# Recommender tower on one core: the layers of a batch tile placed later in the engines' order, their staging transfers shared between SP and ScalarE, one transfer for the gather ids, and the last block's reads split

## The chip, the cores and the metric

The kernel runs on 1 core of one Trainium2 chip. The metric is the device time of one execution in microseconds. The kernel before took 122.29 us, the median of 3 runs (120.83 to 123.03).

## The reference

A batch of 512 samples, each with one dense vector of 128 numbers and 26 table rows of 128 numbers. All pairwise dot products of the 27 vectors go, with the dense vector itself, through a three-layer network. Cut to what matters:

```python
e = jnp.stack([tbl_0[ids[:, 0]], ..., tbl_25[ids[:, 25]]], axis=1)        # (512, 26, 128)
sd = jnp.einsum('bfd,bd->bf', e, dense)                                    # 26 per sample
ss = jnp.einsum('bfd,bgd->bfg', e, e)
pairs = ss[:, iu, ju]                                                      # 325 per sample, iu < ju
h = jnp.concatenate([dense, sd, pairs, dense], axis=1)                     # 607 columns
h = jnp.maximum(h @ W_top1 + b_top1, 0.0)                                  # 512
h = jnp.maximum(h @ W_top2 + b_top2, 0.0)                                  # 256
y = h @ W_top3                                                             # (512, 1)
```

All data is float32. Eight tables (1000 or 1250 rows each) are called hot, the other 18 cold.

## The kernel before, in words

Every engine's program is written out by hand, in its own function (`sp`, `pool`, `pe`, `dve`, `act` in `build`), and the engines meet only through semaphores. An engine takes its instructions strictly in the order written, so a wait of one instruction holds back all that stand behind it.

**Hot tables.** Each hot table is read whole into SBUF by SP. TensorE (PE) spreads the ids over the partitions (`spread_ids`, L329), VectorE (DVE, L531) and ScalarE (ACT, L664, L672) make one-hot matrices from them, and PE picks the rows by matmuls against the table, split into a rounded part `table_hi` (ACT, L644) and a rest `table_lo` (DVE, L540): `pick`, L345. This takes the first 56 us.

**Cold tables.** POOL first adds `gidx` and `bases` to `gids` (L308; two transfers that ACT starts, L630 and L631), then issues 72 indirect DMAs (L316), each of which gathers 128 rows. They are grouped into 25 transpose groups (TG 0 to 24) of 1, 3 or 4 gathers; the pattern is 1, 4, 4 for each 64 samples, and the last are TG 20 (gathers 60 to 63, counted from 1), TG 21 (gather 64), TG 22 (65 to 68), TG 23 (69 to 71) and TG 24 (72). PE transposes a group when its rows have landed (`transposes`, L371), and the groups with even number are copied into the array `vecs` by DVE (L556), those with odd number by ACT (L653): `place`.

**Blocks.** The batch is cut into 16 blocks of 32 samples, four to a tile of 128. `gram(b)` (PE, L387) makes all dot products of block b in one of four PSUM banks; a bank is free again when DVE and ACT have read it. `read_block(b)` (DVE L591, ACT L708, two copies each) writes them to `staging`.

**Folding.** The dot products of a tile lie in `staging` with 27 partitions, and the first layer wants them as rows over 128 partitions. `fold(t)` (SP, L261) does this with ten SBUF to SBUF DMAs, one for each entry of `BANDS`, once the four blocks of tile t are in `staging`. For the last tile (3) only the first two blocks go this way; the last two are moved by PE with matmuls against a selection matrix (`move`, L404) and read back by DVE (`read_moved`, L597).

**Layers.** `layer_1_dense(t)` (L415) and `layer_1(t)` (L422, waits for the ten DMAs of the fold) make the first layer in four column chunks, of which ACT reads two (`read_h1`, L692) and DVE two (L571). `layer_2(t)` (L434) makes two chunks, of which DVE reads one (L576) and ACT the other (`read_h2`, L697). `layer_3(t)` (L442) makes the result, which DVE reads (`read_y`, L581). In the kernel before the layers of tile t stand behind block 4t + 6 (layer 1), 4t + 7 (layer 2) and 4t + 8 (layer 3); those of tiles 2 and 3 are written out behind the loop. There PE's order is: TG 21 and 22, layer 1 of tile 2, gram 14, TG 23, layer 2, move(14), the first six of eight sample groups of gram 15, TG 24, layer 3 of tile 2, the last two groups of gram 15, the dense part of tile 3, move(15), and layers 1, 2 and 3 of tile 3.

The loop over the blocks transposes one group ahead, which sets the place of each wait for gathered rows:

```python
            for b in range(BLOCKS - 2):
                while done <= tg_of(min(b + 1, BLOCKS - 3)):
                    transposes(done)
                    done += 1
                gram(b, 0, GROUPS, tg_of(b))
```

So TG 18 and 19 stand ahead of gram 11 and TG 20 ahead of gram 12, in both kernels. A gather waits until the row tile it overwrites, 19 gathers back, has been transposed.

## Time and profile before

| what | value |
|---|---|
| median of 3 runs | 122.29 us (120.83 to 123.03) |
| the profiled execution | 121.3 us, its span in the trace 119.5 us |
| PE busy / DVE / ACT / POOL | 101.3 / 70.9 / 58.2 / 73.6 us |
| granted TensorE clock, mean | 0.986 |

Times in the trace are microseconds from the start of the span. 1.8 us of the execution lie outside the span. Register, branch, semaphore and DMA-issuing instructions count as busy on no engine; the latter stand as SPq, ACTq and POOLq. A float32 matmul shows as two records, so that L387 x32 is the 16 matmuls of one block. A row's duration holds the drain of its last matmul, so the length of a step of PE is read from its start to the start of the next step.

### The profile page before, as it was taken

What the parts mean: (1) busy time and instruction counts of PE and PEld (TensorE: products, weight loads), DVE (VectorE), ACT (ScalarE), POOL (GpSimd) and SP (SyncE); (2) the same over time, 40 slices, a digit from 0 to 9 for tenths busy, and PEclk for the clock granted to TensorE, in tenths of its full rate; (3) what the DMA queues carried; (4) which work ended last, traced back from release to release, by engine and by line L of the source; (5) the groups of instructions that cost most, each with busy time, mean ns of one, the idle gap of its engine ahead of it and who ended that gap; (6) DMA issues with size and microseconds to landing.
All of it is one profiled execution on the core that took longest, in us unless ns stands there. A gap on an engine that the chain in (4) does not pass through costs nothing.

```text
span 119.5 us, 2694 instructions
## 1 busy us (share of the span) xinstructions
PE 101.3 (85%) x1070; PEld 79.6 (67%) x1070; DVE 70.9 (59%) x129; ACT 58.2 (49%) x110; POOL 73.6 (62%) x81
## 2 busy tenths in 40 slices
PE   4999959999999989497999069999499955999972
PEld 4667625767456656285998069979399745997960
DVE  4579899999999999982584001465023640424030
ACT  4897581969867998403666002446024320422201
POOL 2186877777777777777776777767777774000000
PEclk9999999999999999999999968999999999999999
DMA  2989966295979311211223321232212323100000
GB/s 77 283 193 262 270 196 177 58 285 137 262 213 263 87 44 47 59 51 44 49 70 90 80 52 48 67 84 76 66 44 71 88 65 75 23 7 5 0 0 3
DMA packets 6798, 12.15 MB, mean 102 GB/s; under 512 B 3068, under 2 KB 3985, under 8 KB 6786
## 3 DMA queue, kind: packets, MB, share of 16 engines
q1 hardware_dynamic: 4194, 7.19, 22.2%
q0 software_dynamic: 2304, 4.72, 15.5%
q8 instruction: 8, 0.13, 0.5%
q10 hardware_dynamic: 288, 0.07, 0.3%
q14 instruction: 4, 0.03, 0.1%
HBM read 11.30 MB, written 0.00 MB: 95 GB/s over the span
## 4 chain that ended last, share of the span: by engine, by line
PE 50%; DVE 18%; SPq 16%; issue 6%; DMA 5%; ACT 2%; POOL 1%; POOLq 0%; DVEq 0%
PE ps_gram L345 17%; SPq L261 16%; DVE one_hot L531 10%; PE ps_gram L387 7%; PE ps_act L422 6%; DMA dots<-staging 5%; PE ps_dve L422 5%; DVE table_lo L540 4%; PE ps_tp L334 3%; PE ps_tp L371 3%; DVE staging L591 2%; ACT vecs L648 2%; PE ps_dve L434 2%; PE ps_gram L329 2%; PE ps_act L434 2%
## 5 line engine op out<-in xcount | busy, mean ns | idle before, releaser
L316 POOL DMA_INDIRECT rows<-in_cold,gids x72 | 72.4, 1006 | 22.0 <-issue 20.1
L531 DVE TENSOR_SCALAR one_hot<-ps_gram,row_id 125x512 fp32r<-125x512 f32 x51 | 34.3, 742 | 1.5 <-PE ps_act L329 1.5
L345 PE MATMUL ps_gram<-one_hot,table_hi 125*128 125x512 f32 x68 | 28.8, 444 | 1.5 <-DVE one_hot L531 1.5
L345 PE MATMUL ps_gram<-one_hot,table_lo 125*128 125x512 f32 x68 | 26.7, 412 | 0.0
L345 PEld LDWEIGHTS ps_gram<-one_hot,table_hi 125*128 125x128 f32 x68 | 12.8, 198 | 8.7 <-DVE one_hot L531 6.6
L387 PE MATMUL ps_gram<-vecs 128*59 128x52 f32 x512 | 16.6, 219 | 0.7 <-ACT vecs L648 0.7
L387 PEld LDWEIGHTS ps_gram<-vecs 128*59 128x59 f32 x512 | 14.9, 134 | 2.9 <-issue 1.6
L708 ACT COPY staging<-ps_gram 27x208 f32<-27x208 f32 x32 | 10.4, 326 | 12.0 <-PE ps_gram L387 11.4
L591 DVE COPY staging<-ps_gram 27x208 f32<-27x208 f32 x32 | 11.7, 364 | 7.2 <-PE ps_gram L387 5.6
L648 ACT COPY vecs<-ps_gram 128x512 f32<-128x512 f32 x8 | 8.6, 1070 | 14.9 <-PE ps_gram L345 14.9
L345 PEld LDWEIGHTS ps_gram<-one_hot,table_lo 125*128 125x128 f32 x68 | 13.3, 198 | 3.0 <-DVE table_lo L540 0.8
L571 DVE TENSOR_SCALAR h<-ps_dve,b 128x128 f32<-128x128 f32 x8 | 2.4, 346 | 21.5 <-PE ps_dve L422 21.5
L371 PE MATMUL ps_tp<-ident,rows 128*128 128x128 f32 x72 | 12.1, 283 | 3.5 <-ACT vecs L653 1.7
L422 PE MATMUL ps_act<-dots,w_dots 128*128 128x128 f32 x48 | 7.7, 321 | 7.7 <-DMA dots<-staging 7.3
L371 PEld LDWEIGHTS ps_tp<-ident,rows 128*128 128x128 f32 x72 | 8.0, 140 | 6.9 <-issue 4.8
L422 PEld LDWEIGHTS ps_act<-dots,w_dots 128*128 128x128 f32 x48 | 6.9, 226 | 8.4 <-DMA dots<-staging 7.9
L692 ACT ACTIVATE h<-ps_act,b 128x128 f32<-128x128 f32 x8 | 2.5, 364 | 19.6 <-PE ps_act L422 19.6
L556 DVE COPY vecs<-ps_tp 128x512 f32<-128x512 f32 (+1 forms) x13 | 7.0, 535 | 7.1 <-PE ps_tp L371 7.1
L540 DVE TENSOR_TENSOR table_lo<-table,table_hi 125x1024 fp32r<-125x1024 f32 (+1 forms) x8 | 10.3, 1284 | 0.7 <-ACT table_hi L644 0.7
L672 ACT ACTIVATE one_hot<-staging 125x512 fp32r<-125x512 f32 x17 | 9.7, 626 | 0.0
L644 ACT CAST table_hi<-table 125x1024 fp32r<-125x1024 f32 (+1 forms) x8 | 8.8, 1104 | 0.5 <-DMA table<-in_tbl 0.5
L653 ACT COPY vecs<-ps_tp 128x512 f32<-128x512 f32 (+2 forms) x12 | 6.0, 499 | 2.8 <-PE ps_tp L371 2.6
(49 smaller groups left out, 87.9 us busy)
## 6 DMA issues: line engine op xcount, KB each, us to landing
table<-in_tbl SPq DMA_DIRECT2D x6, 448.0 KB
rows<-in_cold,gids POOLq DMA_INDIRECT x72, 2.7
table<-in_tbl SPq DMA_DIRECT2D x2, 560.0 KB
w_dots<-in_w_dots SPq DMA_DIRECT2D x3, 256.0 KB, 4.4
w_dense<-in_w_dense SPq DMA_DIRECT2D x1, 512.0 KB, 5.7
w<-in_W_top SPq DMA_DIRECT2D x1, 512.0 KB
table<-in_tbl SPq DMA_DIRECT2D x6, 52.0 KB
dense<-in_r_dense_features SPq DMA_DIRECT2D x1, 256.0 KB, 5.7
```

Of the source, the lines that this page charges most:

```text
L261: sp.dma_start(dots[at:at + h, t % 2, 0:steps, c0:c1], staging[a0:a0 + h, t % 2, b0:b0 + steps, c0:c1]).then_inc(s_dots[t], 16)
L316: pool.indirect_dma_start(out=rows[:, g % ROW_RING, :], out_offset=None, in_=ins["cold"], in_offset=bass.IndirectOffsetOnAxis(ap=gids[:, g ...
L345: return pe.matmul(ps_pick[:, i % 2, :], part[0:KP, i % HL_RING, k * D:(k + 1) * D], one_hot[0:KP, (hot_first(i) + k) % HOT_RING, :], star ...
L371: last = pe.transpose(ps_tp[j % 2][:, k * P:(k + 1) * P], rows[:, (TG_FIRST[j] + k) % ROW_RING, :], ident[:, :])
L387: last = pe.matmul(ps_gram[at:at + USED, b % GRAM_RING, g * COLS:(g + 1) * COLS], vecs[:, p0 * PITCH:p0 * PITCH + USED], places[:, p0:p0 + ...
L422: last = pe.matmul(ps_h1[o], w1_dots[:, j, o * P:(o + 1) * P], dots[:, t % 2, j, :], start=False, stop=(j == BAND_STEPS - 1), skip_group_c ...
L531: nc.vector.tensor_scalar(one_hot[0:KP, c % HOT_RING, :], ps_ids_dve[i % 2][0:KP, :], row_id[kt][0:KP, k:k + 1], None, ALU.is_equal).then_ ...
L540: nc.vector.tensor_sub(table_lo[0:KP, i % HL_RING, 0:n], table[0:KP, i % RAW_RING, 0:n], table_hi[0:KP, i % HL_RING, 0:n].bitcast(F32)).th ...
L591: last = nc.vector.tensor_copy(dst, src)
L648: nc.scalar.copy(places[:, :, 1 + i], ps_pick[:, i % 2, :]).then_inc(s_pick_placed, 1)
L672: nc.scalar.activation(one_hot[0:KP, c % HOT_RING, :], distance[0:KP, n, :], ACT.Relu, bias=1.0, scale=-1.0).then_inc(s_hot_act, 1)
L708: last = nc.scalar.copy(dst, src)
```

## The change

The change does five things. (1) The layers of tiles 0 and 1 stand behind later blocks: layer 1 of tile 0 behind gram 9 instead of 6, of tile 1 behind gram 12 instead of 10, and so on by three tables; layer 3 of tile 1 goes behind TG 22, and layer 1 of tile 2 behind gram 14 instead of ahead of it. (2) The ten DMAs of a fold are split: SP issues those of bands 0, 2, 4, 6 and 8, ACT those of bands 1, 3, 5, 7 and 9, right behind its `read_block` of the last block concerned. (3) `gidx` and `bases` become one array and one transfer, begun first of all by SP; `hot_ids` goes to ACT. (4) Block 15 is read in two parts, the first six sample groups as soon as they are there and the last two, which now go to another PSUM bank, behind them. (5) Layer 2 of the last tile goes over its inputs chunk by chunk, into the two banks of the transposes, so that it starts with the two chunks that ACT has read.

```diff
+LAST_BANK, MOVED_BANK = 1, 0
+LAYER_1 = {9: 0, 12: 1}
+LAYER_2 = {10: 0, 13: 1}
+LAYER_3 = {11: 0}
+
+FIRST_GROUPS = GROUPS - P // WIDE // QUADS
...
+        last_ps_h2 = [ps_tp[0][:, 0:P], ps_tp[1][:, 0:P]]
...
-        def moved(b):
-            return ps_gram[:, b % 2, 0:BAND_STEPS * BLOCK].rearrange("r (j c) -> r j c", j=BAND_STEPS)
+        def moved():
+            return ps_gram[:, MOVED_BANK, 0:BAND_STEPS * BLOCK].rearrange("r (j c) -> r j c", j=BAND_STEPS)
+
+        def fold(queue, t, first):
+
+            columns = slice(0, P if t < LAST else BY_DMA)
+            for (a0, h, b0, at), steps in list(zip(BANDS, BAND_DEPTH))[first::2]:
+                queue.dma_start(dots[at:at + h, t % 2, 0:steps, columns],
+                                staging[a0:a0 + h, t % 2, b0:b0 + steps, columns]).then_inc(s_dots[t], 16)
+
+        def fold_after(t):
+
+            return (t + 1) * PER_TILE if t < LAST else t * PER_TILE + BY_DMA // BLOCK
...
-            sp.dma_start(hot_ids[:, :], ins["hot_ids"]).then_inc(s_hot_ids, 16)
+            sp.dma_start(gidx[:, :, :], ins["gidx"]).then_inc(s_gidx, 16)
...
-                blocks = (t + 1) * PER_TILE if t < LAST else t * PER_TILE + BY_DMA // BLOCK
-                sp.wait_ge(s_diag_dve, blocks)
-                sp.wait_ge(s_diag_act, blocks)
-                fold(t, 0, P if t < LAST else BY_DMA)
+                sp.wait_ge(s_diag_dve, fold_after(t))
+                sp.wait_ge(s_diag_act, fold_after(t))
+                fold(sp, t, 0)
...
-            pool.wait_ge(s_gidx, 32)
-            nc.gpsimd.tensor_tensor(gids[:, :], gidx[:, :], bases[:, :], ALU.add).then_inc(s_gids, 1)
+            pool.wait_ge(s_gidx, 16)
+            nc.gpsimd.tensor_tensor(gids[:, :], gidx[:, 0, :], gidx[:, 1, :], ALU.add).then_inc(s_gids, 1)
...
+            def last_layer_2():
+
+                for c in range(OC1):
+                    if c < 2:
+                        pe.wait_ge(s_h1_done_act, 2 * LAST + c + 1)
+                    else:
+                        pe.wait_ge(s_h1_done_dve, 2 * LAST + c - 1)
+                    for o in range(OC2):
+                        last = pe.matmul(last_ps_h2[o], w2[:, c, o * P:(o + 1) * P], h1[:, c, :],
+                                         start=(c == 0), stop=(c == OC1 - 1))
+                        if c == OC1 - 1:
+                            last.then_inc(s_h2, 1)
...
+            layer_3(LAST - 2)
+            gram(b, 0, GROUPS, TGS - 3)
             layer_1_dense(LAST - 1)
             layer_1(LAST - 1)
-            gram(b, 0, GROUPS, TGS - 3)
             transposes(TGS - 2)
             layer_2(LAST - 1)
...
-            gram(b + 1, 0, GROUPS - 2, TGS - 2)
+            gram(b + 1, 0, FIRST_GROUPS, TGS - 2)
             transposes(TGS - 1)
             layer_3(LAST - 1)
-            gram(b + 1, GROUPS - 2, GROUPS, TGS - 1)
+            gram(b + 1, FIRST_GROUPS, GROUPS, TGS - 1, bank=LAST_BANK)
...
-            act.dma_start(gidx[:, :], ins["gidx"]).then_inc(s_gidx, 16)
-            act.dma_start(bases[:, :], ins["bases"]).then_inc(s_gidx, 16)
+            act.dma_start(hot_ids[:, :], ins["hot_ids"]).then_inc(s_hot_ids, 16)
...
+                read_block(b)
                 t = b // PER_TILE
-                read_block(b)
-                if b % PER_TILE == 2 and t >= 1:
-                    read_h1(t - 1)
-                if b % PER_TILE == 3 and t >= 1:
-                    read_h2(t - 1)
+                if b + 1 == fold_after(t):
+                    if t >= 2:
+
+                        act.wait_ge(s_h1_dve, t - 1)
+                    act.wait_ge(s_diag_dve, b + 1)
+                    act.wait_ge(s_diag_act, b + 1)
+                    if t == 0:
+                        act.wait_ge(s_step_zero, 1)
+                    fold(act, t, 1)
+                if b in LAYER_1:
+                    read_h1(LAYER_1[b])
+                if b in LAYER_2:
+                    read_h2(LAYER_2[b])
```

**PE around block 12.** Ahead of TG 20 and behind it, before: L371 are transposes, L387 a block's gram, L415 and L422 layer 1, L434 layer 2, L442 layer 3. The first row is TG 18 and 19.

```order
L371 MATMUL ps_tp<-ident,rows 128x128 x5
L387 MATMUL ps_gram<-vecs 59x52 x16
L434 MATMUL ps_dve<-h,w 128x128 x4
L434 MATMUL ps_act<-h,w 128x128 x4
L371 MATMUL ps_tp<-ident,rows 128x128 x4
L387 MATMUL ps_gram<-vecs 59x52 x16
L442 MATMUL ps_dve<-h,w 1x128 x2
L387 MATMUL ps_gram<-vecs 59x52 x16
L371 MATMUL ps_tp<-ident,rows 128x128 x5
L415 MATMUL ps_act<-dense_t,w_dense 128x128 x2
L415 MATMUL ps_dve<-dense_t,w_dense 128x128 x2
```

And after, from the same TG 18 and 19 (L384 are the transposes, L400 the gram, L431 and L438 layer 1, L450 layer 2, L471 layer 3):

```order
L384 MATMUL ps_tp<-ident,rows 128x128 x5
L400 MATMUL ps_gram<-vecs 59x52 x16
L471 MATMUL ps_dve<-h,w 1x128 x2
L384 MATMUL ps_tp<-ident,rows 128x128 x4
L400 MATMUL ps_gram<-vecs 59x52 x16
L431 MATMUL ps_act<-dense_t,w_dense 128x128 x2
L431 MATMUL ps_dve<-dense_t,w_dense 128x128 x2
L438 MATMUL ps_act<-dots,w_dots 128x128 x6
L438 MATMUL ps_dve<-dots,w_dots 128x128 x6
L400 MATMUL ps_gram<-vecs 59x52 x16
L450 MATMUL ps_dve<-h,w 128x128 x4
L450 MATMUL ps_act<-h,w 128x128 x4
```

Layer 1 of tile 1, which was done before TG 18 and 19, now stands between gram 12 and gram 13, behind TG 20; layer 2 of tile 1 stands behind gram 13.

**ScalarE around block 13.** Before: L708 are the reads of a block, L697 the read of layer 2, L653 a placed group. The first two rows read block 13.

```order
L708 COPY staging<-ps_gram 27x26x8 [waits s_gram]
L708 COPY staging<-ps_gram 27x26x8
L653 COPY vecs<-ps_tp 128x64x2 [waits s_tp]
L692 ACTIVATE h<-ps_act,b 128x128 [waits s_h1_act]
L692 ACTIVATE h<-ps_act,b 128x128
L708 COPY staging<-ps_gram 27x26x8 [waits s_gram]
```

After, from the same read of block 13 (L744; L259 is the fold, L733 the read of layer 2, L689 a placed group):

```order
L744 COPY staging<-ps_gram 27x26x8 [waits s_gram]
L744 COPY staging<-ps_gram 27x26x8
L259 DMA dots<-staging 23x3x64 [waits s_diag_act,s_diag_dve,s_h1_dve]
L259 DMA dots<-staging 18x3x64
L259 DMA dots<-staging 8x3x64
L259 DMA dots<-staging 14x3x64
L259 DMA dots<-staging 1x2x64
L733 ACTIVATE h<-ps_act,b 128x128 [waits s_h2]
L689 COPY vecs<-ps_tp 128x64x2 [waits s_tp]
L744 COPY staging<-ps_gram 27x26x8 [waits s_gram]
```

Five DMAs of the last fold now stand ahead of the read of tile 1's layer 2 and of the placing of TG 21.

## Rows read from the trace of the kernel before

**Rows 1.** The page: the chain that ended last, by line

```profile
PE ps_gram L345 17%; SPq L261 16%; DVE one_hot L531 10%; PE ps_gram L387 7%; PE ps_act L422 6%; DMA dots<-staging 5%; PE ps_dve L422 5%; DVE table_lo L540 4%; PE ps_tp L334 3%; PE ps_tp L371 3%; DVE staging L591 2%; ACT vecs L648 2%; PE ps_dve L434 2%; PE ps_gram L329 2%; PE ps_act L434 2%
```

**Rows 2.** Timeline of POOL: start us, us, what, [idle before <-releaser]

```profile
5.63 0.34 POOL L308 TENSOR_TENSOR gids<-gidx,bases 128x72 int32<-128x72 int32 x1 [4.16 <-DMA bases<-in_bases]
6.26 1.10 POOL L316 DMA_INDIRECT rows<-in_cold,gids  x1 [0.30 <-POOL gids L308]
7.67 1.31 POOL L316 DMA_INDIRECT rows<-in_cold,gids  x1 [0.30 <-issue]
...
85.62 0.95 POOL L316 DMA_INDIRECT rows<-in_cold,gids  x1 [0.30 <-issue]
...
94.38 0.95 POOL L316 DMA_INDIRECT rows<-in_cold,gids  x1 [0.30 <-issue]
```

**Rows 3.** DMA issues: KB each, median us from issue to landing; and ACT's queue

```profile
gidx<-in_gidx ACTq DMA_DIRECT2D x1, 36.0 KB, 1.9
bases<-in_bases ACTq DMA_DIRECT2D x1, 36.0 KB, 4.4
0.74 0.38 ACTq L630 DMA_DIRECT2D gidx<-in_gidx  x1
1.15 0.46 ACTq L631 DMA_DIRECT2D bases<-in_bases  x1
```

**Rows 4.** Timeline of DVE, the first rest of a table

```profile
6.93 1.23 DVE L540 TENSOR_TENSOR table_lo<-table,table_hi 125x1024 fp32r<-125x1024 f32 x1 [0.67 <-ACT table_hi L644]
```

**Rows 5.** Timeline of SP's queue: the ten DMAs of the folds of tiles 2 and 3

```profile
91.25 7.36 SPq L261 DMA_DIRECT2D dots<-staging  x10
98.72 8.12 SPq L261 DMA_DIRECT2D dots<-staging  x10
```

**Rows 6.** Timeline of PE from TG 20 to the end of layer 2 of tile 2

```profile
92.22 0.60 PE L371 MATMUL ps_tp<-ident,rows 128*128 128x128 f32 x4
92.75 1.07 PE L387 MATMUL ps_gram<-vecs 128*59 128x52 f32 x32
93.75 0.60 PE L442 MATMUL ps_dve<-h,w 128*1 128x128 f32 x4
...
96.97 0.65 PE L371 MATMUL ps_tp<-ident,rows 128*128 128x128 f32 x4 [1.36 <-DMA rows<-in_cold,gids]
...
99.83 1.60 PE L422 MATMUL ps_act<-dots,w_dots 128*128 128x128 f32 x12 [1.31 <-DMA dots<-staging]
...
102.70 1.08 PE L387 MATMUL ps_gram<-vecs 128*59 128x52 f32 x32
...
104.09 1.06 PE L434 MATMUL ps_dve<-h,w 128*128 128x128 f32 x8
...
105.97 0.69 PE L404 MATMUL ps_gram<-staging,select 27*32 27x32 f32 x54
```

**Rows 7.** Timeline of all engines, from the dense part of tile 3 to the end

```profile
108.62 0.71 PE L415 MATMUL ps_act<-dense_t,w_dense 128*128 128x128 f32 x4
...
109.71 0.69 PE L404 MATMUL ps_gram<-staging,select 27*32 27x32 f32 x54
...
113.77 0.61 DVE L571 TENSOR_SCALAR h<-ps_dve,b 128x128 f32<-128x128 f32 x2 [3.04 <-PE ps_dve L422]
114.53 1.13 PE L434 MATMUL ps_dve<-h,w 128*128 128x128 f32 x8 [0.79 <-DVE h L571]
...
116.59 0.37 ACT L697 ACTIVATE h<-ps_act,b 128x128 f32<-128x128 f32 x1 [3.53 <-PE ps_act L434]
```

**Rows 8.** Timeline of DVE, the reads of block 13

```profile
95.40 0.74 DVE L591 COPY staging<-ps_gram 27x208 f32<-27x208 f32 x2 [0.31 <-PE ps_gram L387]
```

**Rows 9.** A PE row of tile 0, then windows: busy by engine, PEclk, DMA, GB/s

```profile
69.89 2.93 PE L422 MATMUL ps_act<-dots,w_dots 128*128 128x128 f32 x12 [4.26 <-DMA dots<-staging]
68.00:71.00 3.00, 1.11 (x5) 1.11 (x6) 0.00 (x0) 0.00 (x0) 2.29 (x3) 0.74 0.22 52
...
83.00:86.00 3.00, 1.22 (x11) 1.03 (x9) 0.73 (x2) 0.65 (x2) 2.27 (x3) 1.00 0.21 52
```

More of the change, by code:

```diff
@@ L124, in sem @@
             return ctx.enter_context(nc.semaphore(name))
-        gidx = sb("gidx", [P, GATHERS], I32)
-        bases = sb("bases", [P, GATHERS], I32)
+        gidx = sb("gidx", [P, 2, GATHERS], I32)
         gids = sb("gids", [P, GATHERS], I32)
@@ L256, in load_table @@
                 sp.dma_start(dst[KP_A:KP], whole[KP_A:KP]).then_inc(s_table[i], 16)
-            def fold(t, c0, c1):
-                for (a0, h, b0, at), steps in zip(BANDS, BAND_DEPTH):
-                    sp.dma_start(dots[at:at + h, t % 2, 0:steps, c0:c1],
-                                 staging[a0:a0 + h, t % 2, b0:b0 + steps, c0:c1]).then_inc(s_dots[t], 16)
-            sp.dma_start(hot_ids[:, :], ins["hot_ids"]).then_inc(s_hot_ids, 16)
+            sp.dma_start(gidx[:, :, :], ins["gidx"]).then_inc(s_gidx, 16)
             load_table(0)
@@ L373, in transposes, with gram @@
                 last.then_inc(s_tp, 1)
-            def gram(b, g0, g1, need):
+            def gram(b, g0, g1, need, bank=None):
                 pe.wait_ge(s_placed_dve, need // 2 + 1)
@@ L386, in gram @@
                         at = h * PAIR_PLACES * PITCH
-                        last = pe.matmul(ps_gram[at:at + USED, b % GRAM_RING, g * COLS:(g + 1) * COLS],
+                        last = pe.matmul(ps_gram[at:at + USED, b % GRAM_RING if bank is None else bank,
+                                                 g * COLS:(g + 1) * COLS],
                                          vecs[:, p0 * PITCH:p0 * PITCH + USED],
                                          places[:, p0:p0 + PAIR_PLACES, 0:FIELDS], start=True, stop=True)
-                if g1 == GROUPS:
-                    last.then_inc(s_gram, 1)
+                last.then_inc(s_gram, 1)
             def move(b):
-                pe.wait_ge(s_diag_dve, b + 1)
-                pe.wait_ge(s_diag_act, b + 1)
+                pe.wait_ge(s_diag_dve, b + 1 if b < BLOCKS - 1 else b + 2)
+                pe.wait_ge(s_diag_act, b + 1 if b < BLOCKS - 1 else b + 2)
+                if b == BLOCKS - 1:
+                    pe.wait_ge(s_moved_read, 1)
                 c0 = b % PER_TILE * BLOCK
@@ L504, in _ @@
             layer_1(LAST)
-            layer_2(LAST)
+            last_layer_2()
             layer_3(LAST)
@@ L589, in read_block, with read_last_groups @@
                 for s in (0, 1):
-                    dst, src = diag(b, s)
+                    dst, src = diag(b, s, 0, GROUPS if b < BLOCKS - 1 else FIRST_GROUPS)
+                    last = nc.vector.tensor_copy(dst, src)
+                last.then_inc(s_diag_dve, 1)
+            def read_last_groups():
+                dve.wait_ge(s_gram, BLOCKS + 1)
+                for s in (0, 1):
+                    dst, src = diag(BLOCKS - 1, s, FIRST_GROUPS, GROUPS)
                     last = nc.vector.tensor_copy(dst, src)
@@ L696, in read_h2 @@
                 act.wait_ge(s_h2, 2 * t + 2)
-                nc.scalar.activation(h2[:, 1, :], ps_h2[1], ACT.Relu,
+                nc.scalar.activation(h2[:, 1, :], (ps_h2 if t < LAST else last_ps_h2)[1], ACT.Relu,
                                      bias=b2[:, 1:2]).then_inc(s_h2_done_act, 1)
@@ L706, in read_block, with read_last_groups @@
                 for s in (2, 3):
-                    dst, src = diag(b, s)
+                    dst, src = diag(b, s, 0, GROUPS if b < BLOCKS - 1 else FIRST_GROUPS)
+                    last = nc.scalar.copy(dst, src)
+                last.then_inc(s_diag_act, 1)
+            def read_last_groups():
+                act.wait_ge(s_gram, BLOCKS + 1)
+                for s in (2, 3):
+                    dst, src = diag(BLOCKS - 1, s, FIRST_GROUPS, GROUPS)
                     last = nc.scalar.copy(dst, src)
@@ L714, in _ @@
                     done += 1
+                read_block(b)
                 t = b // PER_TILE
-                read_block(b)
-                if b % PER_TILE == 2 and t >= 1:
-                    read_h1(t - 1)
-                if b % PER_TILE == 3 and t >= 1:
-                    read_h2(t - 1)
+                if b + 1 == fold_after(t):
[6 more added lines that the diff above has]
+                    fold(act, t, 1)
+                if b in LAYER_1:
+                    read_h1(LAYER_1[b])
+                if b in LAYER_2:
+                    read_h2(LAYER_2[b])
             b = BLOCKS - 2
@@ L756, in by_gather @@
         return np.ascontiguousarray(np.concatenate([rest, wide], axis=1).reshape(GATHERS, P).T)
-    arrays["gidx"] = by_gather(cold)
-    arrays["bases"] = by_gather(base)
+    arrays["gidx"] = np.ascontiguousarray(np.stack([by_gather(cold), by_gather(base)], axis=1))
     w1 = np.asarray(inputs["W_top1"])
```

54 lines of the change are left out of this document (28 added, 26 removed).

## The prediction

> **What bounds the kernel now.** I read the chain that ended last first. The reader is to see that from the end of the table phase (56 us) on it runs through SP's ten fold issues (16% of the span, [rows 1]), the landing of their data (5%) and PE's layers. SP needs 7.36 us to issue a fold, 0.74 us for each DMA, and 8.12 us for the last one, 0.81 each [rows 5]. So the folds look like the bound. The timeline of POOL says that this is half of the truth. It never rests: a gather starts every 1.25 us (0.95 and a gap of 0.30) from 6.26 us on, so the rows of a group can't be there before their gather, however early PE is free. From the start of a group's last gather to its transposes, where PE waited for nothing else, it takes 96.97 - 94.38 = 2.59 us [rows 2, 6]. TG 20, whose last gather (the 63rd) starts two gathers or 2.50 us behind the 61st at 85.62, lands at 88.12 + 2.59 = 90.71 us, and TG 22 at 96.97. Before the change PE had done layer 1 of tile 1 by then. After TG 22 it lost only 1.31 us more to the fold of tile 2 [rows 6], and from there to the end it is PE bound, with short reads of DVE and ACT between its steps.
>
> The question is therefore what PE still has to do when TG 20 lands, and whether anything else holds it.
>
> **The gathers start earlier.** The add of the ids waited 4.16 us for `bases`, which took 4.4 us to land behind the tables' first transfers; `gidx`, begun first, took 1.9 [rows 2, 3]. The single transfer is begun at 0.74 us, ahead of the tables in SP's own queue. With 1.9 to 2.5 us it lands at 2.6 to 3.3, and the add (0.34) and two gaps lead to a first gather near 3.4 us, 2.8 us earlier. What arrives at the end is less. The gather that started at 7.67 us, while DVE worked on `table_lo` (6.93 to 8.16), ended 0.82 us after it, 1.31 us instead of 0.95, and the next one started 0.30 later, at 9.28 [rows 2, 4]. Counted from 3.4 us the gathers start at 3.4, 4.8, 6.1 and 7.3: the fourth falls into the same `table_lo` and ends with the same delay, and the fifth starts at 9.28, where the third stood. From there each gather has the place of the one two before it: 2.50 us earlier, and that for any first gather between 3.0 and 4.1 us.
>
> The Trainium skill weighs here against the trace (SBUF — State Buffer, Who interferes with whom): a DVE instruction with two SBUF inputs contends with GpSimd's reads only, and descriptor generation, by an inference of the page, needs the write interface. By that the gathers would run free and keep 2.8 us. The rows above speak against it.
>
> So the 63rd gather lands at 90.71 - 2.50 = 88.21 us. Against that stands one cost: two more gathers now fall into the time in which table 0 lands, and no row shows what that costs. They bring 128 KB, a quarter of the table's bytes; I take 0.2 us (0 to 0.4) by which the table phase, and with it the gathers' places, come later.
>
> **The path from TG 20 on.** PE's order now has TG 20, gram 12, layer 1 of tile 1, gram 13, layer 2 of tile 1, TG 21 and 22. With the lengths of [rows 6], start to next start: transposes 0.53, gram 1.00, layer 1 2.87, layer 2 1.88; the dense part is 1.09 [rows 7]; layer 3 is 0.53, its record of 0.60 less the drain of 0.07 by which a gram's record exceeds its step. Gram 13 ends at 88.21 + 0.53 + 1.00 + 1.09 + 2.87 + 1.00 = 94.70.
>
> Is PE ready at 88.21? Ahead of it stand TG 18 and 19 (four gathers before, so at 83.2), gram 11 and layer 3 of tile 0: it is done at 85.3 and idles 2.9 us. The earlier moves (layer 1 of tile 0 to gram 9, the first two folds on ACT, which hold its reads for 3.8 us each and so PE at TG 11) all end in idle time before TG 19: they cost nothing. Without that cover each would cost its 4 us.
>
> Then comes what I think decides. ACT reads block 13 (0.11 us behind gram 13 and 0.74 for the slower DVE read it waits for, [rows 8]), and from 95.6 us issues its five DMAs of the last fold. At the mean of the two folds shown, (7.36 + 8.12) / 20 = 0.77 us each, it is busy until 99.4. Behind them, in ACT's order, stand the read of layer 2 of tile 1 (0.37, as in [rows 7]) and the placing of TG 21. Layer 3 of tile 1 waits for the one, gram 14 for the other. PE has finished layer 2 at 96.6 and TG 22 at 97.2, and stands until about 99.9. Then: layer 3 0.53, gram 14 1.00, dense part 1.09, layer 1 of tile 2 2.87: 105.4. Layer 2 waits for DVE's read of layer 1; as at the end, where DVE started it at 113.77 and layer 2 came at 114.53, I take 0.78 with the step to DVE [rows 7]. Layer 2 of tile 2 starts at 106.2, and it started at 104.09 [rows 6]: **+2.1 us**. Without ACT's five issues layer 3 would start at 97.2 and gram 14, once DVE has placed TG 22, at 98.1; layer 2 of tile 2 would start at 98.1 + 1.00 + 1.09 + 2.87 + 0.78 = 103.9, -0.2 us.
>
> **The end.** From layer 2 of tile 2 on both kernels do the same work in nearly the same order. The last block's split: DVE's first part, six eighths of 0.74 us, now stands ahead of its placing of TG 24, and may hold it: +0.1 (0 to 0.4). What it shortens, the read behind the last two groups, is hidden anyway, since PE makes the dense part from 108.62 to 109.71 meanwhile [rows 7]: if the dense part were not there, it would gain 0.5. Layer 2 by chunks: PE waited 0.78 us for DVE's read of chunks 2 and 3. Now it starts with ACT's chunks, four matmuls or 0.9 us of work, while DVE reads. Both outputs then end together, and ACT's read, which started at 116.59, starts 0.8 us earlier: **-0.8** (-0.9 to 0).
>
> The sum: +2.1 + 0.1 - 0.8 + 0.2 = **+1.6 us**. The span goes from 119.5 to 121.1, the profiled execution from 121.3 to 122.9. The median of the runs, 122.29, lies 1.0 above the profiled execution and would go to 123.9. I give the middle, 123.4 us. A measurement of this kernel can tell about 2%, 2.4 us, from no change, so this counts as within 2%.
>
> **What an issue costs on ACT is the unknown.** The trace shows no fold from ACT. Its two issues took 0.38 and 0.46 us [rows 3], but these are plain loads of 128 rows; SP's folds took 0.77. I take SP's, the same transfers, as the nearest row. The ends are 0.46 (then ACT is free at 98.1 and the sum is about +0.3) and twice 0.77, below.
>
> **Rivals.**
> - *It pays.* ACT's issues are cheap, or its order doesn't hold PE. Then the sum is between -0.2 + 0.1 - 0.8 + 0.2 = -0.7 and +0.3, at the first 121.1 us by the same middle (121.8 + 0.0 - 0.7). For it: ACT has 7 us less of SP's queue to wait for in the middle. Against: the order of ACT's instructions is plain. Chance 0.22.
> - *The two queues take turns.* SP and ACT now issue their folds in the same moment. If one shared unit makes the descriptors, ACT's five last as long as all ten did, 7.7 us: it is free at 103.3, 3.8 us later, and the time is 123.4 + 3.8 = 127.2. From 50% of sharing on, it costs over 1.9 us more. For it: ACT's second issue, beside a table issue of SP, took 0.08 more than its first [rows 3]. Against: 0.08 is little. Chance 0.13.
> - *The clock falls.* After a standstill of some 4 us TensorE's granted clock was 0.74 in the stretch from 68 to 71 us, a part of it at the lower of the two levels (1.2 instead of 2.4 GHz), and layer 1's first half took 2.93 us, where 1.60 is its length at the upper level [rows 6, 9]; after 1.9 us in 83 to 86 it stayed at 1.00. The new standstill of 2.9 us ahead of TG 20, behind one of 2 us, lies between. The price is 1.3 us, all on the path: 124.7. Chance 0.12.
> - *Faster by over 2%.* The ids land before 2.4 us, so that the fourth gather misses `table_lo` and one more period of 1.25 us is won, ACT doesn't stall, and the first part of the new wait behind TG 20 is filled: -0.7 - 1.25 - 0.6 = -2.6, 119.2 us. Each is possible, all together unlikely. Chance 0.08.
>
> The Trainium skill has a rule for the second rival (Perfetto Trace Analysis, DMA Instruction — HWDGE): a DMA-issuing instruction locks a descriptor generator that two sequencers share, and the profiled time holds the wait for the lock. And one against the change (DMA: Bandwidth & Descriptors, Issuing engines are not separate DMA queues): issuing from several engines saves only the sequencer's time, "usually small relative to the DMA itself". Here the trace disagrees on size: 7.4 us of issues stand against some 2 us from the last issue to layer 1 (98.6 to 99.83, [rows 5, 6]).
>
> **Chances and range.** The forecast has 0.45. Faster by over 2%: the last rival and a little of the first, 0.10. Slower by over 2%: the second and third, and the upper end of the forecast (issues of 1 us on ACT), 0.30. Within 2%: 0.60. The range from 120.6 to 126.5 leaves out about half of the paying case and the faster one below (0.13), and the full taking of turns above (0.07).
>
> **What would show each step.** In the changed profile: the first gather near 3.4 us and the 63rd gather near 85.6; PE idle 2 to 3 us ahead of TG 20's transposes at 88.2; ACT's five fold issues of about 0.77 us between gram 13 and the read of layer 2 of tile 1; PE standing over 2 us for that read ahead of layer 3; layer 2 of the last tile directly behind layer 1, without the wait of 0.8. I am wrong if ACT's read of layer 2 comes before 98 us, if PE reaches TG 20 later than its rows, or if the two queues' issues are longer than SP's alone.

## The result: slower by 3.4%, with a second loss beside the one that was worked out

| | before | after |
|---|---|---|
| median | 122.53 us (4 runs, 120.83 to 123.03) | 126.33 us (4 runs, 124.33 to 127.3) |
| ratio, 95% interval | | 1.034 [1.021, 1.047] |
| profiled execution / its span | 121.3 / 119.5 us | 124.33 / 122.5 us |
| mean granted TensorE clock | 0.986 | 0.958 |

The forecast was 123.4 us, from a sum of +1.6 us, and within 2% of before, whose median was then 122.29 and is 122.53 with a fourth run. The time lies at the upper end of the range, but the medians differ by 3.8 us, and the kernel is slower by more than 2%. Ratios here compare undisturbed executions only, so they can differ a little from the quotient of two medians, and a kernel with too few of them has none.

The page of the changed kernel: the chain that ended last, by engine and by line, and the granted clock in 40 slices.

```profile
PEclk9999999999999999999998599996799995999999
...
PE 54%; DVE 14%; POOL 11%; issue 10%; DMA 4%; ACTq 3%; ACT 3%; POOLq 0%; DVEq 0%
PE ps_gram L358 20%; POOL rows L329 10%; PE ps_gram L400 9%; DVE one_hot L560 7%; PE ps_tp L384 4%; DMA rows<-in_cold,gids 4%; PE ps_act L438 3%; PE ps_dve L438 3%; ACTq L259 3%; PE ps_tp L347 3%; DVE table_lo L569 3%; PE ps_act L431 2%; PE ps_gram L342 2%; ACT vecs L684 2%; PE ps_tp L462 1%
```

SP's fold issues, 16% of the chain in [rows 1], have left it. In their place stand POOL's gathers (10% and 4% for their landing), ACT's issues (ACTq, 3%) and more of PE; and the clock dips at three places instead of one.

Timelines of POOL and DVE, which answer to [rows 2, 4]:

```profile
2.81 0.79 POOL L321 TENSOR_TENSOR gids<-gidx 128x72 int32<-128x72 int32 x1 [1.35 <-DMA gidx<-in_gidx]
3.89 1.10 POOL L329 DMA_INDIRECT rows<-in_cold,gids  x1 [0.30 <-POOL gids L321]
...
6.55 1.99 POOL L329 DMA_INDIRECT rows<-in_cold,gids  x1 [0.30 <-issue]
8.85 0.95 POOL L329 DMA_INDIRECT rows<-in_cold,gids  x1 [0.30 <-issue]
...
85.86 0.94 POOL L329 DMA_INDIRECT rows<-in_cold,gids  x1 [0.30 <-issue]
...
6.50 1.22 DVE L569 TENSOR_TENSOR table_lo<-table,table_hi 125x1024 fp32r<-125x1024 f32 x1 [0.23 <-ACT table_hi L680]
```

The 63rd gather starts at 85.86 us. Before, two gathers behind 85.62 [rows 2], it was 88.12. The gather that starts in `table_lo` ends 0.82 us behind it (8.54 against 7.72), as in [rows 2, 4].

The path from TG 19 on, PE and ACT (L384 transposes, L400 gram, L431 and L438 layer 1, L450 layer 2, L471 layer 3, L462 the last layer 2 by chunks, L733 ACT's read of layer 2):

```profile
83.39 0.94 PE L384 MATMUL ps_tp<-ident,rows 128*128 128x128 f32 x4 [2.32 <-DMA rows<-in_cold,gids]
...
88.37 0.66 PE L384 MATMUL ps_tp<-ident,rows 128*128 128x128 f32 x4 [1.32 <-DMA rows<-in_cold,gids]
88.96 1.08 PE L400 MATMUL ps_gram<-vecs 128*59 128x52 f32 x32
...
94.74 1.16 PE L450 MATMUL ps_dve<-h,w 128*128 128x128 f32 x8
...
96.62 0.71 PE L384 MATMUL ps_tp<-ident,rows 128*128 128x128 f32 x5
100.07 0.60 PE L471 MATMUL ps_dve<-h,w 128*1 128x128 f32 x4 [2.73 <-ACT h L733]
100.60 1.80 PE L400 MATMUL ps_gram<-vecs 128*59 128x52 f32 x32
102.33 1.22 PE L431 MATMUL ps_act<-dense_t,w_dense 128*128 128x128 f32 x4
...
104.16 1.50 PE L438 MATMUL ps_act<-dots,w_dots 128*128 128x128 f32 x12
...
107.79 1.13 PE L450 MATMUL ps_dve<-h,w 128*128 128x128 f32 x8 [0.47 <-DVE h L600]
...
114.81 1.60 PE L438 MATMUL ps_act<-dots,w_dots 128*128 128x128 f32 x12 [0.38 <-DVE dots L633]
...
117.59 1.95 PE L462 MATMUL ps_tp<-h,w 128*128 128x128 f32 x16
120.00 0.60 PE L471 MATMUL ps_dve<-h,w 128*1 128x128 f32 x4 [0.46 <-ACT h L733]
...
95.67 3.93 ACTq L259 DMA_DIRECT2D dots<-staging  x5
99.65 0.37 ACT L733 ACTIVATE h<-ps_act,b 128x128 f32<-128x128 f32 x1 [4.13 <-issue]
```

PE stands from 97.3 us, when its five transposes are done, to 100.07 for a read of 0.37 us, which stands behind five DMA issues of 3.93 us. That is the stall of the prediction. What it lacked stands in the rows of gram 14 and the dense part behind it: gram 14 takes 1.80 us, not 1.08, and from its start to layer 1 of tile 2 3.56 us pass, not 2.09. The windows say why (columns as in [rows 9]):

```profile
97.00:100.00 3.00, 0.33 (x4) 0.10 (x1) 0.69 (x1) 0.35 (x2) 0.94 (x1) 1.00 0.31 75
100.00:103.00 3.00, 2.93 (x39) 2.56 (x40) 0.82 (x3) 0.72 (x4) 0.00 (x0) 0.62 0.03 7
```

PE was busy for 0.33 us of three, and then the granted clock was 0.62: for most of that stretch it was at the lower level of 1.2 GHz.

The issues themselves, by line and queue (min/median/max ns):

```profile
L259 ACTq DMA_DIRECT2D dots<-staging x20: 562/720/850, 60.3 to 98.9; - x20
L259 SPq DMA_DIRECT2D dots<-staging x20: 682/750/955, 60.3 to 99.1; - x20
```

A fold DMA costs ACT as much as SP, 0.72 and 0.75 us, and both queues issue at once almost without holding each other: SP alone had a median of 0.726 us before the change, and a mean step of 0.74 to 0.81 [rows 5].

### The profile page after: what moved, and what is told of

It is laid out like the page before. It is cut to its first block, busy times and chain, and to the rows that moved or that the text cites. A ratio compares the mean times of both kernels' runs of the same rounds, so it can differ in the third digit from the quotient of the medians.

```text
span 122.5 us, 2700 instructions
## 1 busy us (share of the span) xinstructions
PE 103.6 (85%) x1070; PEld 80.5 (66%) x1070; DVE 71.3 (58%) x131; ACT 58.5 (48%) x112; POOL 74.2 (61%) x81
## 4 chain that ended last, share of the span: by engine, by line
PE 54%; DVE 14%; POOL 11%; issue 10%; DMA 4%; ACTq 3%; ACT 3%; POOLq 0%; DVEq 0%
PE ps_gram L358 20%; POOL rows L329 10%; PE ps_gram L400 9%; DVE one_hot L560 7%; PE ps_tp L384 4%; DMA rows<-in_cold,gids 4%; PE ps_act L438 3%; PE ps_dve L438 3%; ACTq L259 3%; PE ps_tp L347 3%; DVE table_lo L569 3%; PE ps_act L431 2%; PE ps_gram L342 2%; ACT vecs L684 2%; PE ps_tp L462 1%
## 5 line engine op out<-in xcount | busy, mean ns | idle before, releaser
L358 PE MATMUL ps_gram<-one_hot,table_lo 125*128 125x512 f32 x68 | 26.0, 402 | 0.0
L620 DVE COPY staging<-ps_gram 27x208 f32<-27x208 f32 (+1 forms) x32 | 11.5, 361 | 20.9 <-PE ps_gram L400 15.7
L744 ACT COPY staging<-ps_gram 27x208 f32<-27x208 f32 (+1 forms) x32 | 10.3, 323 | 22.8 <-PE ps_gram L400 12.7
L384 PE MATMUL ps_tp<-ident,rows 128*128 128x128 f32 x72 | 13.2, 301 | 8.9 <-DMA rows<-in_cold,gids 4.0
L400 PE MATMUL ps_gram<-vecs 128*59 128x52 f32 x512 | 19.1, 235 | 1.1 <-ACT vecs L684 0.7
L400 PEld LDWEIGHTS ps_gram<-vecs 128*59 128x59 f32 x512 | 17.2, 149 | 3.8 <-issue 1.8
L384 PEld LDWEIGHTS ps_tp<-ident,rows 128*128 128x128 f32 x72 | 8.6, 149 | 12.9 <-issue 7.4
L708 ACT ACTIVATE one_hot<-staging 125x512 fp32r<-125x512 f32 x17 | 9.7, 627 | 0.0
L689 ACT COPY vecs<-ps_tp 128x512 f32<-128x512 f32 (+2 forms) x12 | 6.0, 498 | 5.8 <-PE ps_tp L384 5.7
L438 PE MATMUL ps_act<-dots,w_dots 128*128 128x128 f32 x48 | 6.1, 277 | 0.4 <-DVE dots L633 0.4
L438 PEld LDWEIGHTS ps_act<-dots,w_dots 128*128 128x128 f32 x48 | 5.7, 193 | 0.5 <-DVE dots L633 0.5
L438 PE MATMUL ps_dve<-dots,w_dots 128*128 128x128 f32 x48 | 6.0, 275 | 0.0
```

The lines of the kernel that those rows point to most:

```text
L358: return pe.matmul(ps_pick[:, i % 2, :], part[0:KP, i % HL_RING, k * D:(k + 1) * D], one_hot[0:KP, (hot_first(i) + k) % HOT_RING, :], star ...
L384: last = pe.transpose(ps_tp[j % 2][:, k * P:(k + 1) * P], rows[:, (TG_FIRST[j] + k) % ROW_RING, :], ident[:, :])
L400: last = pe.matmul(ps_gram[at:at + USED, b % GRAM_RING if bank is None else bank, g * COLS:(g + 1) * COLS], vecs[:, p0 * PITCH:p0 * PITCH ...
L438: last = pe.matmul(ps_h1[o], w1_dots[:, j, o * P:(o + 1) * P], dots[:, t % 2, j, :], start=False, stop=(j == BAND_STEPS - 1), skip_group_c ...
L620: last = nc.vector.tensor_copy(dst, src)
L708: nc.scalar.activation(one_hot[0:KP, c % HOT_RING, :], distance[0:KP, n, :], ACT.Relu, bias=1.0, scale=-1.0).then_inc(s_hot_act, 1)
```

## The experiments

Twelve kernels ran in three groups of four, each beside the kernel before on the same chip (before: medians of 123.26, 123.20 and 122.87 us, 13 runs each). "Span" and "clock" (the mean granted clock) are those of the profiled execution.

| kernel | median us | ratio [95%] | span | clock |
|---|---|---|---|---|
| after, again | 125.34 | 1.014 [0.999, 1.029] | 124.7 | 0.959 |
| last fold on SP | 122.03 | 0.994 [0.989, 0.999] | 120.7 | 0.971 |
| all folds on SP | 120.90 | 0.987 [0.976, 0.998] | 118.9 | 0.957 |
| PE warm in the wait for ACT | 125.00 | 1.013 [0.996, 1.030] | 123.5 | 0.972 |
| last fold on SP, PE warm ahead of TG 20 | 120.24 | 0.973 [0.952, 0.993] | 118.5 | 0.986 |
| tile 1 earlier | 122.53 | 1.007 [1.002, 1.013] | 120.9 | 0.958 |
| tile 1 earlier, folds on SP | 117.39 | 0.953 [0.940, 0.966] | 118.4 | 0.971 |
| before + folds, ids, last layer 2 | 116.97 | 0.955 [0.940, 0.969] | 114.7 | 0.983 |
| late layers (and split reads) alone | 125.69 | none | 124.8 | 0.932 |
| ids alone | 122.50 | 0.999 [0.992, 1.007] | 120.5 | 0.971 |
| last layer 2 alone | 122.67 | none | 119.8 | 0.972 |
| split folds alone | 119.09 | 0.982 [0.967, 0.996] | 117.4 | 0.970 |

**The change once more** (`after_again`, no edit).

> The changed kernel once more, to see how far its granted clock and span vary. Theory A (ScalarE's five issues of the last fold hold the read of layer 2 of tile 1): PE stands 3.4 us ahead of layer 3 of tile 1 in every execution, and the clock falls behind it in most; span 122 to 125 us, ratio about 1.03. Rival C (the loss is the clock alone, which falls at a random place): the standstill is there only sometimes, and the span varies from 119 to 125.

The standstill ahead of layer 3 is there again (transposes at 98.87, layer 3 at 102.31). So is the clock's fall behind it, gram 14 with 1.85 us. But this time the clock also fell ahead of TG 20, after a standstill of 3.30 us (PE's timeline, TG 20 and gram 12):

```profile
89.19 1.12 PE L384 MATMUL ps_tp<-ident,rows 128*128 128x128 f32 x4 [3.30 <-DMA rows<-in_cold,gids]
90.23 1.85 PE L400 MATMUL ps_gram<-vecs 128*59 128x52 f32 x32
```

In the first profile a fall at TG 19 had kept PE busy for longer ahead of TG 20, and there the wait was 1.32 us. Of the 2.2 us between the two spans 0.8 are later rows, and the rest is this fall: 6.79 us from TG 20 to gram 13 (95.98), where the first profile took 5.36. The ratio here, 1.014, is lower than the first, 1.034, and its interval reaches down to 0.999; the two intervals overlap.

**The last fold wholly on SP** (`fold3_sp`).

```diff
-            for (a0, h, b0, at), steps in list(zip(BANDS, BAND_DEPTH))[first::2]:
+            bands = list(zip(BANDS, BAND_DEPTH))
+            for (a0, h, b0, at), steps in bands[first::2] if t < LAST else bands:
...
-                if b + 1 == fold_after(t):
+                if t < LAST and b + 1 == fold_after(t):
```

> The last fold's ten DMAs all on SP, nothing else changed. Theory A: ScalarE reads layer 2 of tile 1 near 97.0 instead of 99.65 us, layer 3 starts near 97.4, the standstill of 2.7 us (3.4 from the last transposes' start) and the clock's fall behind it go: span 122.5 - 2.3 - 1.4 = about 118.8 us, ratio 0.99 to 1.00. Rival B (the layers put behind TG 20 are the loss): at most 1 us less than the changed kernel, ratio 1.02. Rival C: no difference beyond the scatter.

PE's timeline of this kernel, ahead of TG 20 and from TG 21 and 22 on:

```profile
88.99 0.66 PE L385 MATMUL ps_tp<-ident,rows 128*128 128x128 f32 x4 [3.78 <-DMA rows<-in_cold,gids]
89.57 1.70 PE L401 MATMUL ps_gram<-vecs 128*59 128x52 f32 x32
...
95.91 1.07 PE L401 MATMUL ps_gram<-vecs 128*59 128x52 f32 x32
...
98.80 0.71 PE L385 MATMUL ps_tp<-ident,rows 128*128 128x128 f32 x5
99.44 0.60 PE L472 MATMUL ps_dve<-h,w 128*1 128x128 f32 x4
100.30 1.07 PE L401 MATMUL ps_gram<-vecs 128*59 128x52 f32 x32 [0.26 <-DVE vecs L586]
```

From the five transposes to gram 14 it takes 1.50 us, where the change took 3.98, and gram 14 takes 1.07: both parts of theory A are shown, the queue's 2.5 us and the clock's. The ratio fell from 1.014 to 0.994 beside it, some 2.5 us. The span was 120.7, not 118.8: the clock fell ahead of TG 20, after 3.78 us of standstill. Theory A was right but not the whole. I made it A2: a second loss lies ahead of TG 20.

**All folds on SP** (`folds_sp`: the DMAs of ACT removed, all ten issued by SP).

> All folds on SP, ten DMAs each, as before the change, with the new places of the layers. Theory A: as fold3_sp, about 118.8 us of span, since every fold lands before its layer 1 (tile 2: 87 + 7.4 + 2 = 96.4, needed at 100), and the standstill of 2.7 us ahead of TG 11 goes too, which changes nothing at the end. If the split of the folds is worth something at the new places, this one is slower than fold3_sp by over 0.5 us.

The span is 118.9 as expected, with a fall of the clock that was not, and at the new places of the layers the split of the folds brings nothing: this kernel is, if anything, faster than `fold3_sp` (0.987 against 0.994, intervals that overlap). In the span luck had a part: TG 20's rows came 1.6 us sooner than in the profile of `fold3_sp`, which made up for the fall. The clock fell ahead of TG 20 here too, in PE's timeline:

```profile
87.37 1.11 PE L384 MATMUL ps_tp<-ident,rows 128*128 128x128 f32 x4 [2.63 <-DMA rows<-in_cold,gids]
```

**PE kept warm in the wait for ACT** (`warm_wait`: idle matmuls keep PE busy, so that its clock stays up; they leave the result untouched, since gram 14 overwrites them).

```diff
+            pe.wait_ge(s_diag_dve, b - GRAM_RING + 1)
+            pe.wait_ge(s_diag_act, b - GRAM_RING + 1)
+            for _ in range(11):
+                pe.matmul(ps_gram[:, b % GRAM_RING, 0:P], ident[:, :], ident[:, :], start=True, stop=True)
             layer_3(LAST - 2)
             gram(b, 0, GROUPS, TGS - 3)
```

> The changed kernel with 11 idle matmuls of 128 columns (about 3 us) in PE's standstill ahead of layer 3 of tile 1, into the bank that gram 14 then overwrites. Theory A: the wait for ScalarE stays (layer 3 starts near 100.1), but the clock stays at its upper level behind it, gram 14 takes 1.08 us and not 1.80: span 122.5 - 1.4 = about 121.1 us. Rival C: the clock falls elsewhere all the same and the span stays at 122.5 or above.

PE's timeline, TG 20, gram 13, and from layer 3 of tile 1 on:

```profile
88.09 1.11 PE L384 MATMUL ps_tp<-ident,rows 128*128 128x128 f32 x4 [3.59 <-DMA rows<-in_cold,gids]
...
96.33 1.07 PE L400 MATMUL ps_gram<-vecs 128*59 128x52 f32 x32
...
102.66 0.60 PE L471 MATMUL ps_dve<-h,w 128*1 128x128 f32 x4 [0.27 <-ACT h L737]
103.19 1.08 PE L400 MATMUL ps_gram<-vecs 128*59 128x52 f32 x32
...
105.19 1.50 PE L438 MATMUL ps_act<-dots,w_dots 128*128 128x128 f32 x12
```

At its place it does what was expected: gram 14 takes 1.08 us, and from it to layer 1 pass 2.00 us instead of 3.56, so the fall there costs **1.56 us**. The whole was not at 121.1 but at 123.5, because the clock fell ahead of TG 20 after 3.59 us, and stayed down for longer there: from TG 20 to gram 13 it takes 8.24 us, 2.88 more than the 5.36 of the first profile of the change. So a fall has no one price. The expectation for the span was wrong, and the ratio can't be told from the change's own.

**PE kept warm ahead of TG 20, the last fold on SP** (`fold3_warm20`: 12 such matmuls at the head of block 12's turn, into the bank of gram 12).

> As fold3_sp, with 12 idle matmuls of 128 columns (about 3 us) ahead of TG 20, in PE's standstill between layer 3 of tile 0 and the rows of TG 20. Theory A2 (the second part of the loss is the clock that falls in the standstill ahead of TG 20, 1.4 to 1.8 us): gram 12 takes 1.08 us instead of 1.70 to 1.85 and the dense part 1.1 instead of up to 2.1, span 1.4 us or more below fold3_sp, about 119, ratio 0.98. Rival D (the clock's fall there costs nothing, since the gathers hold PE anyway): the same as fold3_sp, 0.994.

PE's timeline, TG 20, gram 12 and gram 13:

```profile
88.40 0.66 PE L385 MATMUL ps_tp<-ident,rows 128*128 128x128 f32 x4 [0.72 <-DMA rows<-in_cold,gids]
88.99 1.07 PE L401 MATMUL ps_gram<-vecs 128*59 128x52 f32 x32
...
93.76 1.07 PE L401 MATMUL ps_gram<-vecs 128*59 128x52 f32 x32
```

From TG 20 to gram 13 it takes 5.36 us (to 93.76), and in `fold3_sp` 6.92 (88.99 to 95.91): again 1.56. All four runs of this kernel had a mean clock of 0.985 or 0.986. The ratio goes from 0.994 to 0.973, in intervals that just touch, so the size rests on the place: the time won is still there at gram 14, which starts at 98.15 instead of 100.30, 0.6 us of it by earlier rows. A2 is shown, and rival D, by which the gathers would hide the fall, is out.

**Tile 1's layers earlier** (`tile1_early`), and with **all folds on SP** (`tile1_folds_sp`).

```diff
-LAYER_1 = {9: 0, 12: 1}
-LAYER_2 = {10: 0, 13: 1}
-LAYER_3 = {11: 0}
+LAYER_1 = {9: 0, 11: 1}
+LAYER_2 = {10: 0, 12: 1}
+LAYER_3 = {10: 0}
```

> Layer 1 of tile 1 behind gram 11 (ahead of TG 20), its layer 2 behind gram 12, layer 3 of tile 0 behind gram 10; the folds split as in the change. Theory A2: PE works through the standstill ahead of TG 20, the clock doesn't fall there, and ScalarE reads layer 2 of tile 1 ahead of its five issues. But the placing of TG 21 still stands behind them: gram 13 near 92, issues 93.5 to 97.4, gram 14 near 97.8 instead of 100.6, and perhaps the clock falls in that wait. Span about 118 us with the clock up, 119.5 with a fall; ratio 0.97 to 0.99.

> tile1_early with all folds on SP: neither standstill is left. Gram 14 starts near 96, behind the placing of TG 22 whose rows land near 94.5; span about 116.5 us, ratio 0.955 to 0.965. If what the change loses lay in the late place of tile 0's layers or in the gathers, this would not be faster than folds_sp (0.987).

In `tile1_early` PE has no standstill ahead of TG 20 any more. But ACT's five issues moved with the blocks and now hold the placing of TG 21, for which gram 14 waits 3.06 us, and the clock falls behind it (timelines of ACT's queue and PE):

```profile
94.06 3.93 ACTq L259 DMA_DIRECT2D dots<-staging  x5
...
98.40 1.85 PE L400 MATMUL ps_gram<-vecs 128*59 128x52 f32 x32 [3.06 <-issue]
100.17 1.23 PE L431 MATMUL ps_act<-dense_t,w_dense 128*128 128x128 f32 x4
```

I had taken that fall for possible and its end for 119.5; the span was 120.9 and the ratio 1.007, above the expected 0.97 to 0.99: the half cure brought no gain over the kernel before. The fall cost more than 1.56 us here too: layer 1 of tile 2 itself ran in part at the lower level, and from gram 14 to TG 23 it takes 6.79 us, where `fold3_warm20` took 4.68. With the issues on SP as well the ratio is 0.953. Both causes are thus needed to account for the loss, and with both gone the rest of the change pays.

The profiled execution of `tile1_folds_sp` was the longest of five (120.2 us; the others took 116.56 to 117.57), so its span of 118.4 doesn't stand for the kernel. In it PE stood for 5.35 us further ahead, for gathered rows, and the clock fell there:

```profile
73.75 1.12 PE L384 MATMUL ps_tp<-ident,rows 128*128 128x128 f32 x4 [5.35 <-DMA rows<-in_cold,gids]
```

This is TG 16. Layer 1 of tile 0, which stood ahead of it before the change, stands behind it now, and with the later waits gone this standstill is on the path of that execution.

**Everything but the late layers** (`all_but_layers`: the kernel before, with the folds of tiles 0 to 2 split, the one transfer of ids, and the last layer 2 by chunks; the reads of the last block not split).

> The kernel before with three parts of the change: the folds of tiles 0 to 2 split between SP and ScalarE (the last fold on SP, ScalarE's shares behind its reads of the layers), the one transfer of ids, and layer 2 of the last tile by chunks. The layers and the last block's reads stay where they were. Theory A: the folds land 3.6 us sooner, PE's waits of 4.3, 1.8 and 1.3 us for them shrink, the gathers come 2.3 us sooner and layer 2 gives 0.8: until the gathers bind (TG 22 at 94.7) the span goes to about 116 us, ratio 0.96. If the late layers are needed for the rest to pay, it stays above 119.

PE's timeline: TG 22, layer 1 of tile 2, and the last layer 3:

```profile
94.40 0.66 PE L372 MATMUL ps_tp<-ident,rows 128*128 128x128 f32 x4 [0.93 <-issue]
...
96.08 1.60 PE L423 MATMUL ps_act<-dots,w_dots 128*128 128x128 f32 x12
...
112.23 0.60 PE L456 MATMUL ps_dve<-h,w 128*1 128x128 f32 x4 [0.46 <-ACT h L710]
```

Layer 1 of tile 2 starts at 96.1 instead of 99.83 [rows 6], and the span is 114.7, where 116 was expected. This kernel and `tile1_folds_sp` are the fastest here, and can't be told apart, so none of the late places is needed for the lowest time here. It has ACT issue folds as well, in three places, but behind its reads of the layers.

**The parts alone**: `layers_only` (the change with the folds on SP, the old transfers of ids and the old last layer 2), `b_ids`, `b_layer2` and `b_folds` (one part each on the kernel before; in `b_folds` the last fold stays on SP).

> The changed kernel with three of its parts undone: the folds all on SP, the two transfers of ids from ScalarE, layer 2 of the last tile as before. The late layers and the split of the last block's reads stay. Theory A2: the gathers come 2.3 us later and layer 2 costs 0.8 more than in folds_sp (118.9 us): span about 122, ratio 1.01 to 1.02, so that the late layers alone lose 2 to 2.5 us, with PE standing 3 to 5 us ahead of TG 20 and the clock at its lower level behind that. If the late layers were harmless by themselves the ratio would be 1.00 or below.

> The kernel before with the one transfer of ids, begun first by SP, alone. The gathers come about 2.3 us sooner; but PE waits for the folds, whose times hang on SP and not on the gathers, so layer 1 of tile 2 starts at 99.8 as before: ratio 0.995 to 1.00. If the gathers are the bound as well, up to 0.98.

> The kernel before with layer 2 of the last tile by chunks, alone: 0.8 us less at the end, ratio 0.993; the wait of 0.8 us for VectorE's read of layer 1 goes.

> The kernel before with the folds of tiles 0 to 2 split between SP and ScalarE, alone. PE's wait for the fold of tile 0 shrinks from 4.3 to under 1.5 us and the clock stays up there; at the end the rows of TG 22 (97.0) bind instead of the fold of tile 2, and the gain is what PE waited behind them, 1.3 us: ratio 0.985 to 0.99. If the split paid in full, 3.6 us for each of three folds, the ratio would be 0.93.

`layers_only` has no interval; its four runs (122.87 to 126.55) have a median 2.3% above that of before, and the fastest is 1.7% above the fastest of before. That the late layers alone lose 2% is thus likely, but not measured clear of the scatter. In the profile PE stood for 2.94 us ahead of TG 20, and the clock's level from TG 20 on was the lower one, for 2.7 us more than 5.36 up to gram 13 (PE's timeline):

```profile
90.91 1.11 PE L385 MATMUL ps_tp<-ident,rows 128*128 128x128 f32 x4 [2.94 <-DMA rows<-in_cold,gids]
91.95 1.85 PE L401 MATMUL ps_gram<-vecs 128*59 128x52 f32 x32
...
99.00 1.08 PE L401 MATMUL ps_gram<-vecs 128*59 128x52 f32 x32
```

`b_ids` changes nothing that can be measured (0.999), though its gathers end 1.9 us sooner than in the first profile: PE waits for the fold of tile 2, until 99.20. This wait is longer than before, 2.04 against 1.31 us, and the clock falls behind it: from layer 1 to gram 14 it takes 4.51 us (to 103.71) instead of 2.87. `b_layer2`, whose rows also came sooner, shows the same after 2.13 us. `b_folds` gives 1.8%, more than the 1.0 to 1.5% expected. `b_layer2`: from layer 1 of the last tile to layer 3 it takes 5.19 us (112.08 to 117.27), where before it took 6.22 (110.79 to 117.01), so 1.0 us at its place; in the runs this can't be told from the scatter. PE's timeline of `b_ids`, layer 1 of tile 2:

```profile
99.20 2.45 PE L421 MATMUL ps_act<-dots,w_dots 128*128 128x128 f32 x12 [2.04 <-DMA dots<-staging]
```

And of `b_folds`, PE ahead of TG 11, TG 22, and ACT's queue:

```profile
66.32 1.09 PE L372 MATMUL ps_tp<-ident,rows 128*128 128x128 f32 x4 [3.32 <-ACT vecs L654]
...
96.33 0.66 PE L372 MATMUL ps_tp<-ident,rows 128*128 128x128 f32 x4 [0.96 <-DMA rows<-in_cold,gids]
...
60.97 4.20 ACTq L250 DMA_DIRECT2D dots<-staging  x5
```

One step of this expectation missed. The wait for the fold of tile 0 went, but PE now stood for 3.32 us ahead of TG 11, for a placing by ACT that stood behind its five issues of 4.20 us, and the clock fell there. The issues on ACT thus cost PE a standstill in this order too; it shows little at the end, since PE waits for gathered rows later on.

The three parts alone come to 2.1% (1.8, 0.1 and, by the medians, 0.2), and together to 4.5%. The intervals are too wide to show by themselves that the whole is more than the sum; the traces show why it would be. The row of `b_ids` shows PE held by the fold once the gathers are sooner; that of TG 22 in `b_folds` shows it held by the gathers once the folds are. Each hides what the other brings.

## Why the prediction was right and where it was wrong

**The bound** (folds and gathers both, PE bound behind TG 22): right. The traces of the parts alone show it, and the times of all of them together agree.

**The earlier gathers**: right in size, 2.26 us for the 63rd gather against a forecast of 2.50 less 0.2, but by luck. Two of its pieces were off and cancelled. The add of the ids took 0.79 us and not 0.34, so that the first gather stood at 3.89, not 3.4, which the forecast allowed for. But the table phase came earlier, not 0.2 later: by 0.4 us at the first table, so that `table_lo` began at 6.50, just ahead of the third gather at 6.55, and held this one and not the fourth. Each later gather then took the place of the one before it, worth 1.25 us, and not of the one two before. By 0.9 us it came earlier from the third table on (`table_lo` at 18.97 instead of 19.90), and that made up for it; why it came earlier no run here shows. In `fold3_sp`, where `table_lo` began at 6.93 as before, the fourth gather was the one held (7.79 to 8.97), as forecast. What no single trace could show: the gathers' end moves between executions by more than half of that. Without the edit the last gather started at 99.4, 99.5, 97.7 and 97.8 us in four profiles, with it at 95.5 to 97.5 in ten; the means differ by 2.0.

**The path from TG 20 on**: right to the end of gram 13. It was to end at 94.7 (0.2 later with the tables' term) and ended at 94.74; the dense part and layer 1 took 3.77 us, 0.19 less than the 3.96 of the sum.

In the gathers' start the trace stands against the Trainium skill (SBUF — State Buffer, Who interferes with whom), whose inference would have let them run free of `table_lo`: the gather that started in it took 1.99 us, its neighbours 0.95.

**ACT's five issues**: right in mechanism and size. 0.79 us each against 0.77, the read of layer 2 at 99.65 against 99.4, layer 3 at 100.07 against 99.9. `fold3_sp` takes them away and with them 2.5 us of standstill.

**The clock**: here the prediction failed. "The clock falls" was a rival with a chance of 0.12, at one place, for 1.3 us, and the forecast's own new standstill behind TG 22 was followed by steps priced at the upper level: "layer 3 0.53, gram 14 1.00, dense part 1.09". The sum of +1.6 had no term for it. The profiled execution has one such fall on the path, behind the read of ACT (1.56 us: 106.4 with the tables' term was forecast for layer 2 of tile 2, 107.79 came), and other executions have a second one ahead of TG 20 (`after_again` and four more of the experiments, 1.4 to 2.9 us). With the first the sum is +3.2 against +3.0 in the profiled execution. That the second, in a part of the runs, makes up the rest to the medians' +3.8 is argued: those runs have no trace, only clocks of 0.931 to 0.945. [Rows 9] held the warning. I read the 1.9 us of waiting (1.78 in the trace) after which the clock stayed up as speaking for 2.9 us, and gave the fall ahead of TG 20 a chance of 0.12, where it came in five of the seven profiles with tile 1's layers late. The price of 1.3 us, from the 2.93 us of layer 1's first half, left out what a fall takes from the steps beside it.

**The end**: the split reads cost 0.33 us (layer 3 of tile 2 to the last groups of gram 15: 0.86 us against 0.53 before), of which 0.24 are left at move(15); 0.1 was taken and 0.4 was the bound. Layer 2 by chunks gave 1.0 at its place, against 0.8. From layer 2 of tile 2 to the end of the span the change gains 0.7 us (14.71 against 15.41), as forecast.

**The rivals**: the two queues don't take turns (0.72 and 0.75 us an issue, side by side). The rule of a shared, locked descriptor generator (the Trainium skill, Perfetto Trace Analysis, DMA Instruction — HWDGE) shows here in hardly longer issues, 0.750 us on SP against 0.726 alone. "It pays" did not come, and `all_but_layers` shows that it would have, without the late layers. Two small readings of the prediction are off and change nothing: from the end of SP's last issue to layer 1 it is 1.2 us by its own rows (98.61 to 99.83), not some 2, and with issues of 0.46 us ACT would be free at 97.9, not 98.1.

## What to carry to other kernels

An order by hand that moves work behind a wait for data moves the same length of standstill ahead of it. Before moving, write down for each engine what it does while the data is awaited, and what in the same queue then stands behind the moved piece. DMA issues cost a compute engine 0.7 us each of its own order. Spread them over engines only where nothing short and urgent stands behind them.

Price a new standstill of PE of over 2 us twice: its own length, and what half speed may take behind it, here 1.4 to 2.9 us. And when two bounds take turns, a part that brings nothing alone (here the ids, 0.999) can pay together with the other.
